# A residual load on another queue, and a normalisation spread over the last stage

### Which function is being tuned?

```python
# time mixing, then channel mixing, as one residual branch
h = layernorm(x);  hp = shift(h)
r = sigmoid(mix(h, hp, mu_r) @ Wr.T); k = mix(h, hp, mu_k) @ Wk.T; v = mix(h, hp, mu_v) @ Wv.T
wkv = exp(u + k) * v / (exp(u + k) + 1e-8)
x1 = x + (r * wkv) @ Wout.T                                   # stage "o"
h2 = layernorm(x1); h2p = shift(h2)
k2 = square(relu(mix(h2, h2p, cmu_k) @ cWk.T))                # stage "ck"
x2 = x1 + sigmoid(mix(h2, h2p, cmu_r) @ cWr.T) * (k2 @ cWv.T) # stages "cr", "cv"
y = layernorm(x + x2)                                         # the third normalisation
w = clip(round(W / mean|W|), -1, 1) * mean|W|                 # ternary weight
out = layernorm(y + y @ w.T + bias)                           # stage "f8", fourth normalisation
```

### Which lines change?

Three things. The loads of block 0 of the residual into `X` are issued by ScalarE, behind the last eviction of stage r, and not by SyncE. The third normalisation of blocks 1 and 2 (n = 7, 8) leaves the last slices of cr and cv and goes into stage f8: n = 7 is applied during f8 of block 0 and n = 8 during f8 of block 1, with the matmuls of its sums and the casts `x3` moved to match; block 0 (n = 6) stays, with its pieces at other places, and the fourth normalisation of blocks 0 and 1 is applied a few slices later. `math` is cut in two parts on both engines, so that other work of the engine stands between the parts. The eviction of f8 gets buffers of its own.

```diff
--- before.py
+++ after.py
@@ -166,6 +166,7 @@
     XIN = RS + 6 * 1376
     xa = at("xa", [128, 4, 2, XP], F32, XIN)
     xp = at("xp", [128, 5, XP], F32, XIN)
+    f8t = at("f8t", [128, 4, XP], F32, XIN)
     ffst = at("ffst", [128, 2, 1024], F32, XIN)
     ffsc = at("ffsc", [128, 1024], FP8, XIN + 8192)
     w_t = at("w_t", [128, 2, 1024], FP8, XIN + 9216)
@@ -366,8 +367,8 @@
                 tern_load(t + 4)
         tern_load(FF1)
         tern_load(FF1 + 1)
-        for b in range(3):
-            e.wait_ge(s_mm, U[("o", 8, b - 1) if b else ("r", 15, 2)] + 1)
+        for b in (1, 2):
+            e.wait_ge(s_mm, U[("o", 8, b - 1)] + 1)
             for g in range(4):
                 e.dma_start(out=X[:, b, 4 * g + 1:4 * g + 5, :],
                             in_=xB[b, :, 4 * g:4 * g + 4, :]).then_inc(s_xo[b][g], 16)
@@ -570,9 +571,9 @@
                 ln_stats(5)
             if key == ("cr", SL - TAIL + 1, 1):
                 ln_stats(6)
-            if key == ("cr", SL - TAIL + 1, 2):
+            if key == ("f8", 1, 0):
                 ln_stats(7)
-            if key == ("f8", 3, 0):
+            if key == ("f8", 5, 0):
                 ln_stats(8)
             if key == ("f8", 3, 1):
                 ln_stats(9)
@@ -588,17 +589,24 @@
                 e.wait_ge(s_st1, 2 * (q - 1))
             e.activation(sqt[:, q % 2, :, 0:343], sx[:, g, :, 0:343], AF.Square).then_inc(s_sq1, 1)
 
-        def math(n):
+        def math_mean(n):
             c0, c1_ = ln_cols(n)
-            a, bt = al[:, n % 2, c0:c1_], be[:, n % 2, c0:c1_]
             wait_sum(e, n)
             if n >= 2:
                 e.wait_ge(s_z, z_count(n - 2))
-            e.activation(bt, ps[P_SUM][:, c0:c1_], AF.Square).then_inc(s_msq, 1)
+            e.activation(be[:, n % 2, c0:c1_], ps[P_SUM][:, c0:c1_], AF.Square).then_inc(s_msq, 1)
+
+        def math_rstd(n):
+            c0, c1_ = ln_cols(n)
+            a = al[:, n % 2, c0:c1_]
             e.wait_ge(s_var, n + 1)
             e.activation(a, a, AF.Ln, bias=_f32(EPS_LN)).then_inc(s_ln, 1)
             e.wait_ge(s_ln, n + 1)
             e.activation(a, a, AF.Exp, bias=_f32(0.0), scale=_f32(-0.5)).then_inc(s_rs, 1)
+
+        def math(n):
+            math_mean(n)
+            math_rstd(n)
 
         def scaled1(n, g):
             q = 8 * n + g
@@ -629,7 +637,7 @@
                 i = 16 * b + s
                 if i >= 4:
                     e.wait_ge(s_x5, i - 3)
-                e.activation(aT[:, i % 4, lo:W], bank(key)[:, lo:W], AF.Identity,
+                e.activation(f8t[:, i % 4, lo:W], bank(key)[:, lo:W], AF.Identity,
                              bias=vec[:, V_FB, s:s + 1], scale=scale_t[:, 0:1]).then_inc(s_ea, 1)
             elif w in ("r", "cr"):
                 e.activation(r_t[:, b, lo:W], bank(key)[:, lo:W], AF.Sigmoid).then_inc(s_ea, 1)
@@ -723,6 +731,10 @@
                         if h < 32:
                             absum(h)
                             h += 1
+                if (w, s) == ("r", SL - 1):
+                    for g in range(4):
+                        e.dma_start(out=X[:, 0, 4 * g + 1:4 * g + 5, :],
+                                    in_=xB[0, :, 4 * g:4 * g + 4, :]).then_inc(s_xo[0][g], 16)
         for b in range(3):
             for s in range(SL):
                 if s % 2:
@@ -769,8 +781,8 @@
                 evict("cr", s, b)
                 if s % 2 == 0:
                     square3(b, s - 1)
-                if b >= 1 and s == SL - TAIL + 1:
-                    math(5 + b)
+                if b == 1 and s == SL - TAIL + 1:
+                    math(6)
                 if b == 2:
                     for k in range(4 * (s - SL + TAIL), 4 * (s - SL + TAIL + 1)):
                         x3(0, k)
@@ -787,24 +799,39 @@
                 evict("f8", s, b)
                 if s % 2:
                     square5(b, s)
-                if s == 4:
-                    math(8 + b)
-                if b == 0:
-                    for k in (2 * s % 16, 2 * s % 16 + 1):
-                        x3(1 if s < 8 else 2, k)
+                if b == 0 and s in (3, 7):
+                    math_mean(7 if s == 3 else 8)
+                if b == 0 and s in (4, 8):
+                    math_rstd(7 if s == 4 else 8)
+                if b and s == 5:
+                    math_mean(8 + b)
+                if b and s == 6:
+                    math_rstd(8 + b)
+                if b == 0 and s >= 6 and s < 14:
+                    x3(1, 2 * s - 12)
+                    x3(1, 2 * s - 11)
+                if b == 1 and s >= 2 and s < 10:
+                    x3(2, 2 * s - 4)
+                    x3(2, 2 * s - 3)
         math(11)
 
     def vector_prog(e):
-        def math(n):
+        def math_var(n):
             c0, c1_ = ln_cols(n)
-            a, bt = al[:, n % 2, c0:c1_], be[:, n % 2, c0:c1_]
             wait_sq(e, n)
             e.wait_ge(s_msq, n + 1)
-            e.scalar_tensor_tensor(a, bt, -1.0, ps[P_SQ][:, c0:c1_], ALU.mult,
-                                   ALU.add).then_inc(s_var, 1)
+            e.scalar_tensor_tensor(al[:, n % 2, c0:c1_], be[:, n % 2, c0:c1_], -1.0,
+                                   ps[P_SQ][:, c0:c1_], ALU.mult, ALU.add).then_inc(s_var, 1)
+
+        def math_shift(n):
+            c0, c1_ = ln_cols(n)
             e.wait_ge(s_rs, n + 1)
-            e.scalar_tensor_tensor(bt, ps[P_SUM][:, c0:c1_], -1.0, a, ALU.mult,
-                                   ALU.mult).then_inc(s_ab, 1)
+            e.scalar_tensor_tensor(be[:, n % 2, c0:c1_], ps[P_SUM][:, c0:c1_], -1.0,
+                                   al[:, n % 2, c0:c1_], ALU.mult, ALU.mult).then_inc(s_ab, 1)
+
+        def math(n):
+            math_var(n)
+            math_shift(n)
 
         def scale_rows(n, src, size):
             c0, c1_ = ln_cols(n)
@@ -977,7 +1004,7 @@
             lo = lo_of("f8", b)
             e.wait_ge(s_ea, EV[("f8", s, b)])
             e.tensor_add(x4c(b, s)[:, 1 + lo:343], x4c(b, s)[:, 1 + lo:343],
-                         aT[:, i % 4, lo:W]).then_inc(s_x5, 1)
+                         f8t[:, i % 4, lo:W]).then_inc(s_x5, 1)
 
         e.memset(ones[:, :], 1.0 / 2048.0).then_inc(s_ones, 1)
         e.wait_ge(s_vec, 16)
@@ -1055,28 +1082,36 @@
         for b in range(3):
             for s in range(SL - TAIL, SL):
                 evict_cv(s, b)
+                if b == 1 and s == SL - TAIL:
+                    math_var(6)
+                if b == 1 and s == SL - TAIL + 1:
+                    math_shift(6)
                 if s % 2 == 0:
                     fold4(6, "cv", b, s // 2 - 1)
-                if b >= 1 and s == SL - TAIL:
-                    math(5 + b)
-                    z3(5 + b, b - 1, 0)
-                if b >= 1 and s == SL - TAIL + 1:
-                    z3(5 + b, b - 1, 1)
-                    z3(5 + b, b - 1, 2)
-                if b >= 1 and s == SL - 1:
-                    z3(5 + b, b - 1, 3)
+                if b == 1 and s >= SL - TAIL + 1:
+                    z3(6, 0, 2 * (s - SL + TAIL) - 2)
+                    z3(6, 0, 2 * (s - SL + TAIL) - 1)
             fold4(6, "cv", b, 7)
             fold_end(6 + b)
         for b in range(3):
-            n = 8 + b
             for s in range(SL):
                 add_f8(s, b)
                 if s % 2 and s >= 3:
                     fold4(9, "f8", b, s // 2 - 1)
-                if s == 4:
-                    math(n)
-                if s in (5, 7, 9, 11):
-                    z3(n, (b + 2) % 3, s // 2 - 2)
+                if b == 0 and s in (3, 7):
+                    math_var(7 if s == 3 else 8)
+                if b == 0 and s in (4, 8):
+                    math_shift(7 if s == 4 else 8)
+                if b == 0 and s in (5, 7, 9, 11):
+                    z3(7, 1, s // 2 - 2)
+                if b == 1 and s in (0, 2, 4, 6):
+                    z3(8, 2, s // 2)
+                if b and s == 5:
+                    math_var(8 + b)
+                if b and s == 6:
+                    math_shift(8 + b)
+                if b and s in (8, 10, 12, 14):
+                    z3(8 + b, b - 1, s // 2 - 4)
             fold4(9, "f8", b, 7)
             fold_end(9 + b)
         math(11)
```

### Where does the old version spend its time?

The page is one execution under the profiler, slowest core; times in us unless marked ns, Lnnn a source line. Parts: engine busy times, 40 slices in busy tenths (PEclk is TensorE's granted clock), DMA queues, the critical chain, the costliest instruction groups (busy, mean ns, idle before and its releaser), DMA issues.

```text
span 1131.3 us, 19210 instructions; the slowest of 8 cores (1126.4 to 1131.3 us)
## 1 busy us (share of the span) xinstructions
PE 993.3 (88%) x6374; PEld 651.5 (58%) x6374; DVE 612.3 (54%) x935; ACT 426.0 (38%) x783; POOL 104.0 (9%) x209
## 2 busy tenths in 40 slices
PE   7488829999999999929999998999999996699990
PEld 4254506666666666616656565666666664366660
DVE  0779791111115535316688879222444457767987
ACT  3569772335311111101235587611111122466341
POOL 2450001000000000200013000000000000000000
PEclk9789859999999999969999999999999998699995
DMA  9862119999957998898379723696858641200213
GB/s 222 199 163 63 51 38 180 210 235 265 219 85 168 190 212 155 154 209 274 120 166 208 130 72 70 149 210 141 188 114 192 114 96 59 75 1 1 101 76 125
DMA packets 52080, 161.18 MB, mean 142 GB/s; under 512 B 5776, under 2 KB 16144, under 8 KB 51984
## 3 DMA queue, kind: packets, MB, share of 16 engines
q0 software_dynamic: 17280, 62.92, 32.6%
q1 hardware_dynamic: 31248, 80.13, 24.1%
q10 hardware_dynamic: 3456, 16.91, 4.4%
HBM read 197.56 MB, written 21.10 MB: 193 GB/s over the span
## 4 chain that ended last, share of the span: by engine, by line
PE 61%; DVE 13%; issue 9%; DMA 8%; ACT 7%; DVEq 1%; ACTq 0%; SPq 0%; POOL 0%; POOLq 0%
PE ps L549 57%; DVE M L837 3%; DMA ffst<-wt_ffn 3%; DMA X<-xB 2%; ACT aT L678 2%; ACT aT L613 2%; DMA xa<-xB 2%; PE ps L492 2%; PE ps L487 1%; DVE X L812 1%; DVE Xh L933 1%; DVE x4b L812 1%; DMA wts<-w_t 1%; ACT Xh L685 1%; DVE S L877 1%
## 5 line engine op out<-in xcount | busy, mean ns | idle before, releaser
L549 PE MATMUL ps<-M,wsl 128*128 128x342 bf16 (+1 forms) x2304 | 339.7, 309 | 23.5 <-DVE M L837 22.5
L549 PEld LDWEIGHTS ps<-M,wsl 128*128 128x128 bf16 x2304 | 225.8, 98 | 137.2 <-issue 28.7
L549 PE MATMUL ps<-mb,wsl 128*128 128x342 bf16 (+2 forms) x1536 | 229.9, 312 | 28.3 <-DVE X L897 22.0
L549 PE MATMUL ps<-Xh,wsl 128*128 128x342 bf16 (+1 forms) x1536 | 223.6, 308 | 0.0
L549 PEld LDWEIGHTS ps<-mb,wsl 128*128 128x128 bf16 x1536 | 150.7, 98 | 107.8 <-issue 30.8
L549 PEld LDWEIGHTS ps<-Xh,wsl 128*128 128x128 bf16 x1536 | 149.7, 97 | 74.2 <-issue 0.8
L635 ACT ACTIVATE r_t<-ps 128x342 f32<-128x342 f32 (+2 forms) x96 | 43.5, 453 | 262.7 <-PE ps L549 258.4
L848 DVE TENSOR_TENSOR tmp<-ps,s_t 128x342 f32<-128x342 f32 (+1 forms) x48 | 24.6, 512 | 190.9 <-PE ps L549 166.3
L549 PE MATMUL ps<-Xh,w 128*128 128x342 bf16 (+1 forms) x768 | 115.6, 312 | 9.5 <-ACT Xh L685 9.5
L549 PEld LDWEIGHTS ps<-Xh,w 128*128 128x128 fp8e4 x768 | 75.8, 99 | 49.1 <-issue 12.3
L613 ACT ACTIVATE aT<-xa,vec,c1mug 128x342 f32<-128x342 f32 (+1 forms) x144 | 84.9, 661 | 31.8 <-DVE M L837 19.7
(11 more groups left out here) (92 smaller groups left out, 763.8 us busy)
## 6 DMA issues: line engine op xcount, KB each, us to landing
ffst<-wt_ffn SPq DMA_DIRECT2D x64, 512.0 KB, 10.1
sx<-xB SPq DMA_DIRECT2D x24, 344.0 KB, 8.0
xa<-xB SPq DMA_DIRECT2D x24, 344.0 KB, 3.4
X<-xB SPq DMA_DIRECT2D x12, 688.0 KB, 12.9
x1s<-X ACTq DMA_DIRECT2D x12, 688.0 KB, 10.2
xp<-x1s SPq DMA_DIRECT2D x48, 172.0 KB, 4.1
wsl<-wt_r POOLq DMA_DIRECT2D x16, 512.0 KB, 10.2
wsl<-wt_k POOLq DMA_DIRECT2D x16, 512.0 KB, 10.3
```

What stands on the lines that cost most here:

```text
L549: mm = e.matmul(bank(key)[:, lo:W], lhs[:, k, :], rhs, start=(k == 0), stop=(k == CH - 1))
```

### What were the times without the change?

| | |
|---|---|
| time, median of three runs | 1134.62 us |
| the profiled execution: its own time | 1132.81 us |
| the profiled execution: span of the slowest core (core 5) | 1131.3 us |
| spans of the eight cores | 1126.4 to 1131.3 us |
| busy: TensorE / VectorE / ScalarE | 993.3 / 612.3 / 426.0 us |
| TensorE waits for eviction of stage o (line 897) | 22.0 us, once |
| TensorE waits for the sums of a normalisation (line 888) | 21.6 us, 4 times |
| TensorE waits for casts and mixes on ScalarE (line 685) | 9.5 us, 2 times |
| mean granted TensorE clock, all cores | 0.937 to 0.943 |

### Did it help?

New time over old: 1.0043, so close to no change.

The changed kernel takes 1139.1 us in the median, and the ratio to the kernel before is 1.0043 (95% interval 1.0025 to 1.0061): 5 us slower, not 30 us faster. The profiled execution took 1138.01 us, with a span of 1136.4 us on its slowest core. In some executions four or all eight cores ran at a lower clock for a time; the medians of the changed kernel and of the experiments include these, which raises none by more than 0.5 us, and the ratios and their intervals leave them out.

A forecast was written before the change was run, and what follows sets the result against it. TensorE was taken as the limit, with the change acting on two places where it stands still. From 1134.6 us it took off 20 us (stage o) and 10 us (end of cv, net of f8): about 1104 us, range 1092 to 1118.

The forecast's parts named there:

- Both terms of the sum: 20 us from the earlier residual load in stage o, and 10 us from normalisation moved from cv's end into f8.
- The gain at the end of cv: End of cv: without block 1's normalisation pieces and row operations, evictions and last casts come about 15 us earlier.
- What f8 gives back: Stage f8: 1 us for extra sums on TensorE, 2 us for waits on sums, 3 us at the end.
- The residual loads: 20 us booked: Start of stage o: ScalarE's earlier load removes the 22.00 us eviction wait; 20 us of the 22 gained.
- up to 8 us later: Stage o: output weights come up to 8 us later, while TensorE wants them 22 us earlier.
- 10 us of gain even if weights became the new wait: Stage o: lower bound of 10 us on the 20 us booked, if weights become the new wait.
- The strongest way to end slower: Stage o's wait returns for weights; f8's 12.6 us VectorE work plus some 6 us outweigh 15 us gained: about 1138 us.

### Why was the prediction wrong?

I predicted 1104 us, within 1092 to 1118, and 80% for a gain of over 2%. It came out at 1139 us, slower than before by 0.43%. Both terms of the sum failed, in different ways.

**The main cause.** The normalisation part alone gives the whole result: without the change of the residual loads the kernel took 1138.9 us, 1.0045 of the kernel before. It moves VectorE's work to a place where TensorE must wait for it. The first eviction of f8 does come about 16 us earlier behind the sums of block 0 of the third normalisation (32.4 us instead of 48.4), but from there to the last sums it takes 147 us instead of 125 (57.6 + 48.4 + 41.0 for the three blocks against 48.6 + 38.3 + 37.6). It is the place and not the amount: with the loads early and all of the moved pieces whole, but every one of them in block 0 of f8, from its first slice on, where VectorE had idled, VectorE was as busy as in the changed kernel (138.0 against 138.4 us over those stretches), and the kernel took 1124.7 us, 0.9912 of the kernel before.

**The gain at the end of cv: right.** I said that without the row operations and four pieces of block 1 there, the last casts come about 15 us earlier. They came 16 us earlier.

**What f8 gives back: mis-sized, 6 us booked and 22 us measured.** I let VectorE lag by six units, 14 us, because of the six banks, and took most of the rest for hidden. But TensorE takes the sums of a block four units behind that block's last one, in order, so four units, some 9 us, are all that is hidden. (The terms were 15 less 6, so 9 us, of which the sum took 10; that slip is of no weight.) VectorE's timeline at the end of block 1 of f8, one round of two slices and the start of the next:

```profile
1058.64 0.51 DVE L1006 TENSOR_TENSOR x4b<-x4b,f8t 128x342 f32<-128x342 f32 x1
1059.06 0.86 DVE L904 TENSOR_TENSOR S<-S,x4b 128x684 f32<-128x684 f32 x1
1059.84 0.86 DVE L907 TENSOR_TENSOR S<-S,sqt 128x684 f32<-128x684 f32 x1
1060.69 0.52 DVE L1006 TENSOR_TENSOR x4b<-x4b,f8t 128x342 f32<-128x342 f32 x1
1061.12 1.57 DVE L839 TENSOR_TENSOR x4b<-x4b,al 128x1360 f32<-128x1360 f32 x1
1062.80 1.57 DVE L844 TENSOR_TENSOR x4b<-x4b,be 128x1360 f32<-128x1360 f32 x1
1064.29 0.51 DVE L1006 TENSOR_TENSOR x4b<-x4b,f8t 128x342 f32<-128x342 f32 x1
```

A round with a piece in it takes 5.65 us (1058.64 to 1064.29), while TensorE makes its two units in 4.7 us (12 units took 28.0 us). Block 1 has eight rounds with a piece, of which the earlier ones took up to 6.8 us, and VectorE ended it 19 us behind TensorE: the last matmul of block 1 ended at about 1054.9 us and its sums could be taken at 1074.15 us. TensorE waited 8.5 us for them, and the matmuls behind the wait ran at half the clock at first. With the four pieces of block 2 cut to 8 columns, so that they cost next to nothing, block 1 of f8 (the stretch between the sums of f8's blocks 0 and 1) took 41.9 us instead of 48.4. In these 48.4 us VectorE was busy for 41.0 only. It waited 6.6 us for ScalarE's evictions of f8, and in ScalarE's program those stand behind squares that themselves waited 23.3 us for VectorE's additions. So a part of the length of block 1 is the two engines waiting for each other, and no run took that part away alone.

A further part of the error is one that I gave no price: the pieces of the fourth normalisation moved from slices 5 to 11 to slices 8 to 14, close to the last evictions. Put back, on top of that cut, they gave another 2.3 us in block 1 and 3.1 us in block 2; 1.3 us in block 1 stay without a tested cause.

In block 0 of f8 the changed kernel loses 9 us: 1.2 us for the sums of block 1, which now fall there, 1.9 us of waiting for `be` (the next sums may not be taken before the row operations of the last are done), 1.0 us more of waits for casts and sums together, and the rest, 4.7 us, in longer busy time; the granted clock on that stretch was 0.90 against 0.96. This split of block 0 is read from the two traces only; no run took its parts away one by one.

**The residual loads: 20 us booked, nothing measured.** With this part alone the kernel took 0.9996 (0.9986 to 1.0007) of the time before. The loads did land early and the 22 us wait did go. The step that failed is that the output weights would come only "up to 8 us later" than they did, too little to hold TensorE. The DMA engines were full from 472 us to 530 us in the kernel before, so the weights were coming in during the 22 us wait, and TensorE's wait for the residual hid its next wait, for them. The share of 1.03 that I set beside the residual load was read from 472 to 480 us, before that load was issued: the engines were full without it. Room there was only before, from 460 to 472 us, where the share was 0.62 and 0.67 and rose to 1.01 and 1.00 with the early load. With the residual first, TensorE waited 15.7 us for weights, in seven parts, and these short stops cost 4.8 us more of busy time at a lowered clock (53.0 against 48.3 us). With half of the bytes of those weights the stretch from the first matmul of o to the first sums fell from 70.1 to 46.9 us, its 20 units of matmuls. I had kept 10 us of gain even if weights became the new wait; nothing was left. The Trainium skill, on the page "DMA: Bandwidth & Descriptors", section "Issuing engines are not separate DMA queues", states that loads issued from different engines run on the same 16 DMA engines and that a second issuing engine only saves the time to issue. The trace agrees: the share was 1.01 to 1.05 from 472 to 520 us with the loads on ScalarE's queue, and no time was won.

**The strongest way to end slower** that I named, 1138 us, has the right number and nearly the right mechanism: the wait returns as a wait for weights, and VectorE's moved work comes through. That the number fits is partly luck: I had set 18.6 us of loss against 15 us of gain, and the traces show 22 against 16. I gave it no chance of its own; it lies within 2% of the kernel before, to which I gave 16%, as the outcome does. That was too small, since both halves stood in rows that I had read: full DMA engines, and a last wait for sums that was already 8.45 us long.

### What carries over to other kernels?

When a stage waits for a transfer while the DMA engines are full, ask what else lands during the wait; an earlier issue then only reorders the bytes, and the bytes that are still due ahead of the next use bound the gain. When work is moved on an engine that is off the critical path, lay it out slice by slice against the matmuls and count how far the engine may lag until the next thing that TensorE takes in order, which can be sums and not a bank; a sum over the stage hides both the idle start and the overfull middle. Look also at what that engine waits for: a second engine that in its program order waits for the first one's results makes each round longer than the work in it. Prefer to put such work in the engine's idle slices early in a stage, away from the last evictions.

### What did the runs show of the hardware?

Several short waits can cost more than one long wait in clock. In stage o one wait of 22.0 us left 48.3 us of busy time, and seven waits of together 15.7 us left 53.0 us, for the same 322 matmuls; undisturbed they took 46.8 us. All cores show it: 47.9 to 49.3 us of busy time before, 53.0 to 55.3 us in the changed kernel. The granted clock of the changed kernel was 0.65 from 496 to 504 us and 0.71 from 512 to 520 us, a mean of the two levels of 1.2 and 2.4 GHz, and 1.00 from 440 to 488 us, where TensorE had no wait. The Trainium skill, on the page "TensorE: Matmul & The Clock Gate", section "Part 1: The HAM clock gate", states that the array's clock is halved when TensorE has been idle; the trace agrees, as the unit behind the wait of 5.23 us took 4.72 us and one at full clock about 2.4 us.

The output weights, which are cast from f32 to bf16 on their way, moved at 162 GB/s with full DMA engines where they prevailed (472 to 480 us before, share 1.03), and a stretch with mostly uncast transfers, loads of the residual and stores of ScalarE's queue, showed 343 GB/s (512 to 520 us before, share 1.00). So the GB/s of a window says little about whether the engines have room; the share does.
